# A selective-scan and FFN kernel: norm and Silu of z in one ScalarE operation ahead of the transpose, VectorE copying it out of PSUM, and every matmul placed by itself

## The chip, the core and the metric

The kernel runs on one core of a Trainium2 chip, all data in f32. The metric is the time of the device in microseconds (us), median of several runs. A core has five engines that run side by side, each through its own list of instructions in order, and wait for each other only by semaphores: PE (TensorE, matmuls and transposes), DVE (VectorE), ACT (ScalarE), POOL (GpSimd), and SP (SyncE), which here only issues DMAs.

## The reference, cut to what matters

```python
u     = silu(causal_conv4(in_proj_w @ ctx) + conv_b)          # (B, 512 channels, 512 steps)
dt_lo, Bm, Cm = split(x_proj_w @ u)                           # 16, 16 and 16 rows
delta = softplus(dt_proj_w @ dt_lo + dt_proj_b)
# for each step l, each channel e, each of 16 states n:
state = state * exp(-delta * exp(A_log)) + (delta * u) * Bm[n]
y     = sum_n(state * Cm[n]) + D * u
x     = x + transpose(y * silu(z))                            # z = layernorm(x), as (channel, step)
x     = x + layernorm(x) @ sum_r(factors[r]) / sqrt(8) + bias # over the 512 columns
```

Four batches, x of 512 x 512. z is the layernorm of x along x's last axis, and that same array is read as (channel, step) by the gate: row t of x is gate channel t. The product y * silu(z) is transposed back before it is added to x.

## The kernel before, in words

A batch has 16 states n and 4 channel tiles e of 128, so 64 **units**, k = 64 b + 4 n + e, 256 in all. A unit is one scan over the 512 steps: ACT makes `decay` = exp(delta * a) (L489, 8 buffers); PE transposes B times du for this n and e into one of 2 PSUM banks `dbu` (L718, from `bx_t`, which ACT makes once for each n, four operations, in `scale`, L478); DVE scans (L605, 5 buffers `state`); POOL multiplies by C's row (L410, 8 buffers `prod`); PE adds the product into the PSUM bank `acc[e]`, transposing it (L739, `add`, 4 units behind its own transposes). C's rows come by DMA: each batch's rows are stored to DRAM by SP and read back to all partitions in four groups (L370, L376). The four banks of `acc` begin with D * u (L729, `start_sums`), which for batches 1 to 3 waits for the `x1` of the batch before.

All other work is in **stages** (a kind, a batch b, a number j) that each engine does between its units. The order is written out by hand in the tables `PE_AT`, `ACT_AT`, `DVE_AT`, `POOL_AT`: a number is the unit of that batch behind which the stage stands in the engine's list (64 b is added to it; so -9 in batch 1's table is unit 55, and below 0 in all stands ahead of the first scan; PE has half steps, .5 being behind the unit's add). An engine waits in place for what a stage needs. The stages: `conv`, `tap`, `usilu`, `xproj`, `dt`, `soft`, `du`, `dut`, `bt` prepare the next batch (projection L759, taps L619, u L526, x_proj L769, delta L640, du transposed L794 and copied L559); `zstat`, `zrstd`, **`znorm`** (POOL, L431: z = (x - mean) * rstd, `zs`), **`zt`** (PE, L799, transposes `zs` into a `spare` PSUM bank) and **`zsilu`** (ACT, L538, Silu out of that bank back to `zs`) prepare the gate; `gate` (DVE L650, acc times zs) and `x1` (L654) close a batch; `x1t` (PE L810) and ACT's copy (L565) give `h_t`, and `ffn0` and `ffn` (PE L818) are its product with the summed factors, 16 matmuls of 128x512 in a batch, whose output DVE scales and adds (L678) and SP stores (L386). The last batch has its own order: its last four states run tile by tile (`KEEP`, `held_row`), from rows that ACT makes ahead (`hold`, L516), and its FFN is split into 12 early matmuls (`ffa`, L824) and 4 last (L827). The factors are summed by seven accumulating DMAs from POOL's queue (`factor`, L455). The two banks `spare` are shared by all the stages that `BANKS` lists; a stage waits until the stage before it in its bank is emptied. SP's list is fixed: for each batch the context of the batch after next, the C rows of the next, the stores of this one, then x of the batch after next (L391 to L398).

A Silu after an Exp or Ln needs another table (L528, L538, `ACT_TABLE_LOAD`); the Silus of z stand next to those of the next batch's u.

Of the kernel before, what the change touches and what calls it, by code (L numbers as in the profile page):

```python
# [38 lines left out]
ACT_AT = [
    dict(far=(-16, -13, -11), conv=(-15, -14, -12, -9), usilu=(-10, -8, -7, -6), xproj=(-5,), dt=(-4, -3, -2, 1),  # L40
         bt=(-1,), dut=(0, 1.01, 3.01, 3.02), zrstd=(14,), zsilu=(31, 31.01, 31.03, 31.05), x1t=(72, 85, 93, 100),
         rstd=(78.02,)),
    dict(conv=(-61, -49, -45, -41), usilu=(-32.98, -32.96, -32.94, -32.93), xproj=(-25,), bt=(-22,),
         dt=(-21, -20.99, -17, -6), dut=(-13, -12.99, -8, -3), zrstd=(20,), zsilu=(30, 30.01, 30.03, 30.05),
         x1t=(83, 85, 90, 99), rstd=(88,)),
    dict(conv=(-50, -49.99, -45, -39), usilu=(-33.98, -33.96, -33.94, -33.93), xproj=(-31,),
         dt=(-25, -13, -12.98, -5), dut=(-12.99, -9, -4.99, -1), bt=(-12.97,), zrstd=(17,),
         zsilu=(27, 27.01, 27.03, 27.05), x1t=(74, 81, 85, 97), rstd=(91,)),
    dict(conv=(-59, -49, -46, -42), usilu=(-36.98, -36.96, -36.94, -36.93), xproj=(-33,), dt=(-23, -18, -16, -4),
         dut=(-9, -3.99, -1, -0.99), bt=(-8,), zrstd=(18,), zsilu=(25, 25.01, 25.02, 25.03), hold=(38, 40, 47, 49),  # L50
         x1t=(62, 63, 63.01, 63.03), rstd=(63.02,)),
]
# [823 lines left out]
```

## Time and profile before

| | |
|---|---|
| median of 3 runs | 504.07 us (503.71 to 505.72) |
| profiled execution | 505.77 us, its span 504.0 us |
| granted TensorE clock, mean | 0.97 of 2.4 GHz |
| busy PE, POOL, DVE, ACT | 86%, 82%, 81%, 80% |
| instructions | 7607 |
| DMA | 37.30 MB, mean 74 GB/s |

The page's shares are of the whole span. In the views, a line such as L605 is one of kernel.py; "idle before" is the time that the engine stood still just ahead of the group's instructions, with the instruction that ended most of it behind the arrow; `x256` counts instructions. A matmul of 128x512 in f32 shows as two records, a transpose as one; the ends of PE's records are modelled, their starts are not. Windows are in us from the start of the span.

### The profile page before, as it was taken

How to read it: one execution, taken by the hardware profiler on the slowest of the kernel's cores; microseconds unless marked ns; L12 is line 12 of the kernel's file. 1: busy time of each engine (PE TensorE's matmuls, PEld its weight loads, DVE VectorE, ACT ScalarE, POOL GpSimd, SP SyncE). 2: the span in 40 equal slices, each digit the busy share in tenths (PEclk: the TensorE clock that was granted, in tenths of full speed). 3: DMA queues.
4: the chain of work that ended last, by engine and by line, in shares of the span. 5: the costliest groups of instructions: out<-in, count | busy, mean ns of one | idle time of the engine just before them, and what ended most of it. 6: DMA issues, size and time to landing. Idle time of an engine off the chain costs nothing. (4 is left out here: it accounts for less than half of the span.)

```text
span 504.0 us, 7607 instructions
## 1 busy us (share of the span) xinstructions
PE 434.0 (86%) x2640; PEld 312.1 (62%) x2640; DVE 410.4 (81%) x467; ACT 404.3 (80%) x659; POOL 412.5 (82%) x323
## 2 busy tenths in 40 slices
PE   8869869878787989999969776999988768999997
PEld 3238656656574666567748556646776757667763
DVE  2689987888999995669998986557999978569985
ACT  4779978999996879938996877697899978989400
POOL 0299999998985898859975898485999799959973
PEclk9968999999999999999997999899999989999999
DMA  8385064377065000028120000000542000010002
GB/s 288 128 336 85 1 125 68 101 169 167 4 166 83 2 0 2 21 74 318 50 85 1 2 1 1 0 28 35 170 188 86 1 0 1 21 43 22 2 1 83
DMA packets 13495, 37.30 MB, mean 74 GB/s; under 512 B 1601, under 2 KB 1729, under 8 KB 11409
## 3 DMA queue, kind: packets, MB, share of 16 engines
q1 hardware_dynamic: 9184, 28.84, 15.2%
q0 software_dynamic: 3696, 7.34, 9.0%
q10 hardware_dynamic: 576, 0.64, 0.4%
q8 instruction: 21, 0.34, 0.3%
q14 instruction: 18, 0.14, 0.1%
HBM read 32.49 MB, written 4.33 MB: 73 GB/s over the span
## 5 line engine op out<-in xcount | busy, mean ns | idle before, releaser
L410 POOL TENSOR_TENSOR prod<-state,c_row 128x512 f32<-128x512 f32 x256 | 326.9, 1378 | 58.1 <-DVE state L605 38.9
L605 DVE TENSOR_TENSOR_SCAN state<-decay,dbu 128x512 f32<-128x512 f32 x252 | 293.6, 1205 | 43.6 <-PE dbu L718 16.9
L489 ACT ACTIVATE decay<-delta,a_neg 128x512 f32<-128x512 f32 x256 | 170.2, 713 | 33.1 <-DVE state L605 32.7
L718 PE MATMUL dbu<-ident,bx_t 128*128 128x128 f32 x976 | 155.7, 283 | 39.7 <-ACT bx_t L478 19.2
L739 PE MATMUL acc<-ident,prod 128*128 128x128 f32 x1024 | 158.6, 278 | 14.6 <-POOL prod L410 11.8
L718 PEld LDWEIGHTS dbu<-ident,bx_t 128*128 128x128 f32 x976 | 111.2, 143 | 78.7 <-DVE state L605 36.2
L478 ACT ACTIVATE bx_t<-du_t,bt 128x512 f32<-128x512 f32 x236 | 150.5, 710 | 0.1
L739 PEld LDWEIGHTS acc<-ident,prod 128*128 128x128 f32 x1024 | 120.1, 143 | 30.2 <-POOL prod L410 24.8
L818 PE MATMUL spare<-w_ffn,h_t 128*128 128x512 f32 x96 | 43.4, 599 | 0.6 <-DVE delta L640 0.3
L431 POOL TENSOR_SCALAR zs<-xin,zmv,zrs 128x512 f32<-128x512 f32 x16 | 34.5, 2182 | 1.1 <-ACT zrs L535 1.0
L678 DVE SCALAR_TENSOR_TENSOR xin<-spare,xrs,xin 128x512 f32<-128x512 f32 x13 | 9.8, 750 | 25.2 <-PE spare L818 22.2
L818 PEld LDWEIGHTS spare<-w_ffn,h_t 128*128 128x128 f32 x96 | 17.4, 190 | 20.6 <-issue 18.7
L426 POOL TENSOR_TENSOR work<-delta,u 128x512 f32<-128x512 f32 x16 | 21.5, 1345 | 10.5 <-DVE delta L640 10.5
L619 DVE SCALAR_TENSOR_TENSOR work<-spare,chan,work 128x511 f32<-128x511 f32 (+2 forms) x36 | 25.9, 724 | 0.7 <-ACT work L498 0.7
L565 ACT COPY h_t<-spare 128x512 f32<-128x512 f32 x16 | 9.2, 577 | 21.0 <-PE spare L810 21.0
L759 PE MATMUL spare<-ctx_t,w_in 128*128 128x512 f32 x48 | 24.6, 638 | 0.6 <-ACT h_t L565 0.6
L729 PE MATMUL acc<-d_diag,u 128*128 128x128 f32 x128 | 18.8, 295 | 0.0
L729 PEld LDWEIGHTS acc<-d_diag,u 128*128 128x128 f32 x128 | 17.6, 212 | 0.5 <-issue 0.5
L769 PE MATMUL spare<-u,w_xp 128*48 128x512 f32 x32 | 15.3, 600 | 1.2 <-ACT u L526 1.2
L439 POOL TENSOR_TENSOR xin<-xin,bias_row 128x512 f32<-128x512 f32 x12 | 15.0, 1282 | 0.0
L538 ACT ACTIVATE zs<-spare 128x512 f32<-128x512 f32 x16 | 9.2, 596 | 6.4 <-PE spare L799 6.3
L785 PE MATMUL spare<-xdbl,w_dt 16*128 16x512 f32 x24 | 13.4, 638 | 0.9 <-ACT bt L550 0.9
(92 smaller groups left out, 341.2 us busy)
## 6 DMA issues: line engine op xcount, KB each, us to landing
c_row<-c_scratch SPq DMA_DIRECT2D x16, 1024.0 KB, 5.5
w_ffn<-factors POOLq DMA_DIRECT2D x7, 1024.0 KB, 9.3
xin<-x SPq DMA_DIRECT2D x4, 1024.0 KB, 6.6
out<-xin SPq DMA_DIRECT2D x16, 256.0 KB, 2.0
ctx_t<-ctxT SPq DMA_DIRECT2D x3, 512.0 KB, 3.7
w_ffn<-factors SPq DMA_DIRECT2D x1, 1024.0 KB, 10.0
ctx_t<-ctxT ACTq DMA_DIRECT2D x2, 256.0 KB, 4.0
w_in<-winT SPq DMA_DIRECT2D x2, 256.0 KB, 3.8
```

Of the source, the lines that this page charges most:

```text
L410: nc.gpsimd.tensor_tensor(prod[:, k % SPR], state[:, k % SST], c_row[:, n], ALU.mult).then_inc(multiplied, 1)
L426: nc.gpsimd.tensor_tensor(work[:, j], delta[:, b % 2, j], u[:, j], ALU.mult).then_inc(du_ready, 1)
L431: nc.gpsimd.tensor_scalar(zs[:, j], xin[:, b % 2, j], zmv[:, j, 0:1], zrs[:, j:j + 1], ALU.subtract, ALU.mult).then_inc(z_normed, 1)
L478: nc.scalar.activation(bx_t[:, r % SBX, t], du_t[:, b % 2, t], ACT.Copy, scale=bt[:, b % 2, t, DR + n:DR + n + 1]).then_inc(bx_ready, 1)
L489: nc.scalar.activation(decay[:, k % SDA], delta[:, b % 2, e], ACT.Exp, scale=a_neg[:, e, n:n + 1]).then_inc(decay_ready, 1)
L605: nc.vector.tensor_tensor_scan(state[:, k % SST], decay[:, k % SDA], bu[:, k] if k < ET else dbu[k % SDBU][:], 0.0, ALU.mult, ALU.add).the ...
L619: nc.vector.scalar_tensor_tensor(out=work[:, e, s:], in0=bank_of["conv", b, e][:, :L - s], scalar=taps[:, e, DC - 1 - s:DC - s], in1=work[ ...
L718: last = nc.tensor.transpose(dbu[k % SDBU][:, t * P:(t + 1) * P], row[:, t, e * P:(e + 1) * P], ident[:])
L729: last = nc.tensor.matmul(acc[e][:, t * P:(t + 1) * P], u[:, e, t * P:(t + 1) * P], d_diag[:, e], start=(t == 0), stop=False, skip_group_c ...
L739: last = nc.tensor.matmul(acc[e][:, t * P:(t + 1) * P], prod[:, k % SPR, t * P:(t + 1) * P], ident[:], start=False, stop=(n == NS - 1), is ...
L759: last = nc.tensor.matmul(bank[:], w_in[:, c, j * P:(j + 1) * P], ctx_t[:, c], start=(c == 0), stop=(c == KT - 1))
L818: last = nc.tensor.matmul(bank[:], h_t[:, j, c], w_ffn[:, c], start=(c == 0), stop=(c == ET - 1))
```

## The change

- `znorm` is gone from POOL. ACT's `zsilu` reads x itself and computes Silu(rstd * x - mean * rstd) in one activation, with a scale and a bias for each partition, into `zs`. A new DVE stage `zshift` makes -mean * rstd for the four tiles at once. `zt` on PE transposes the result, and a new DVE stage `zcopy`, four in a batch, copies it from PSUM into `zs`. So the order is Silu, transpose, copy, where it was norm, transpose, Silu.
- Finer placement: each matmul of `conv`, `xproj`, `wmean` and `ffn` has a place of its own (they stood in pairs or fours, `conv0`, `xproj0`, `ffn0`, `ffa` being their first parts). The products B times du of each state (`scale` and `hold`) become a stage `row` of ACT with a place for each state; which buffer a state uses stays as it was.
- All places are new, those of the other stages too, and the banks with them.

The diff, cut to its core:

```diff
 PE_AT = [
-    dict(conv0=(-17, -15, -13, -11), conv=(-16, -14, -12, -10), xproj0=(-9,), xproj=(-8,), dt=(-7, -6, -5, -3),
-         brow=(-4,), bt=(-2,), dut=(-1, 0.5, 1.51, 1.52), zt=(21, 25.5, 28, 28.01), x1t=(65, 79.5, 87.5, 95.51),
-         wmean=(80,), ffn0=(99, 100, 101, 102), ffn=(99.01, 100.01, 101.01, 102.01)),
...
-         bt=(-25.49,), dut=(-15.5, -14.5, -9, -4), zt=(16.5, 24, 26, 26.01), x1t=(78, 79, 84.5, 97.5),
-         ffn0=(99.5, 100.5, 100.52, 106.5), ffn=(99.51, 100.51, 100.53, 106.51)),
...
-         dut=(-17.5, -14.5, -7.5, -4.5), bt=(-16.5,), zt=(16.51, 21.5, 25, 25.5), x1t=(66.5, 68.5, 79, 94),
-         ffn0=(96, 96.02, 96.04, 96.06), ffn=(96.01, 96.03, 96.05, 103.5)),
...
-         dut=(-14.5, -7.5, -5.5, -4.5), bt=(-12.5,), zt=(13.5, 16, 19, 21), x1t=(56.5, 61.5, 66.5, 67.55),
-         ffa=(57.5, 59.5, 62.5, 62.51, 62.52, 64.5, 67.5, 67.51, 67.52, 67.53, 67.54, 67.56),
-         ffn=(67.57, 67.58, 67.59, 67.6)),
+    dict(conv=(-20, -19, -18, -17, -16, -15, -14, -13), xproj=(-12, -11, -10, -8), dt=(-7, -6, -5, -2), bt=(-4,),
+         brow=(-3,), dut=(-1, 0.52, 1.5, 1.51), zt=(37, 38.5, 38.51, 64), x1t=(66, 69, 69.5, 73),
+         wmean=(71.02, 71.03, 71.04, 71.05),
+         ffn=(74.5, 76.5, 76.51, 78.5, 83.5, 88.5, 88.51, 88.52, 97.5, 97.51, 97.52, 97.53, 98.5, 98.51, 115.5, 119.5)),
+    dict(conv=(-73, -63.5, -63.49, -63.47, -60.5, -60.49, -30.5, -30.49), xproj=(-24.5, -23, -22.99, -14.5),
+         dt=(-13, -12.99, -10, -8.5), bt=(-9,), dut=(-6.5, -5.5, -5, -4), zt=(38.5, 67.5, 67.51, 68.5),
+         x1t=(66.5, 69, 69.5, 70),
+         ffn=(75.5, 75.51, 75.52, 75.53, 76, 84.5, 84.51, 84.52, 88.5, 88.51, 88.52, 97.5, 106, 106.01, 106.02, 106.03)),
+    dict(conv=(-57, -56.99, -36, -35.99, -34.5, -34.49, -33, -32.99), xproj=(-21.5, -21.49, -21.48, -21.47),
+         bt=(-20,), dt=(-18, -14, -11, -8.49), dut=(-7, -6, -5.99, -5), zt=(44.5, 46.5, 67.5, 68.5),
+         x1t=(66.5, 66.51, 69, 70.5),
+         ffn=(76.5, 82.5, 82.51, 84.5, 92.5, 94.5, 94.51, 99.5, 102.5, 106.5, 106.51, 118.5, 129.5, 130.5, 130.51, 130.52)),
+    dict(conv=(-58.49, -58.48, -54.5, -54.49, -24, -23.99, -23.98, -23.97), xproj=(-13.5, -13.49, -13.48, -13.47),
+         bt=(-12,), dt=(-11.99, -11, -8.5, -8.49), dut=(-6.5, -5.5, -5.49, -4.5), zt=(59, 61, 62.5, 63.5),
+         x1t=(66.53, 67.5, 67.52, 67.54),
+         ffn=(67.51, 67.53, 67.55, 67.56, 67.57, 67.58, 67.59, 67.6, 67.61, 67.62, 67.63, 67.64, 67.65, 67.66, 67.67, 67.68)),
...
-         dut=(-9, -3.99, -1, -0.99), bt=(-8,), zrstd=(18,), zsilu=(25, 25.01, 25.02, 25.03), hold=(38, 40, 47, 49),
...
+    dict(far=(-16, -14, -12), conv=(-15, -13, -11, -9), usilu=(-10, -8, -7, -6), xproj=(-5,), dt=(-4, -3, -1, 0),
+         bt=(-2,), dut=(0.01, 1, 3, 4),
+         row=(None, 5, 5.01, 5.02, 9, 14, 17, 21, 25, 29, 32.02, 41.04, 41.06, 44, 50, 53), zrstd=(5.03,),
+         zsilu=(41, 41.01, 41.02, 41.03), x1t=(66.03, 69, 72, 79.01), rstd=(79,)),
+    dict(conv=(-63.98, -32, -31.99, -26), usilu=(-22.95, -22.93, -22.92, -22.91), zrstd=(-19.99,), xproj=(-12,),
+         dt=(-10.99, -10.98, -6.99, -3), bt=(-7,), dut=(-2.99, -1, -0.99, 1),
+         row=(2, 2.01, 2.02, 3, 11, 18, 22, 25, 29, 33, 37.01, 39.08, 42, 50.01, 54.01, 56.01),
+         zsilu=(39, 39.01, 39.02, 39.03), x1t=(67.03, 73, 75, 76.01), rstd=(92,)),
+    dict(conv=(-47, -30, -27, -26.98), usilu=(-24.96, -24.95, -24.94, -24.93), xproj=(-14,), bt=(-13.98,),
+         dt=(-10, -8, -6, -1), dut=(-0.99, 0, 0.01, 2),
+         row=(3, 3.01, 3.02, 4, 14, 17.01, 21, 25, 29, 33, 37, 41, 44, 50.01, 50.05, 52.01), zrstd=(49,),
+         zsilu=(50, 50.02, 50.03, 50.04), x1t=(66, 68, 70, 76), rstd=(101,)),
+    dict(conv=(-52, -47, -19, -17), usilu=(-13.94, -13.93, -13.92, -13.91), xproj=(-12,), bt=(-11.98,),
+         zrstd=(-11.97,), dt=(-11, -10.99, -6, -5.99), dut=(-4, -2, -1.99, -1),
+         row=(0, 0.01, 0.02, 3, 12.01, 17, 21, 26, 29, 33, 38, 41, 41.01, 41.02, 41.03, 45),
+         zsilu=(63, 63.01, 63.02, 63.03), x1t=(63.04, 63.05, 63.06, 63.07), rstd=(63.08,)),
...
+    dict(tap=(-22, -21, -20, -19, -18, -17, -16, -15, -14), dt=(-13, -12, -11, -7), soft=(-10, -8, -6, -2),
+         bu=(-9, -5, -4, -3), zstat=(2, 2.01, 2.02, 2.03), zshift=(5,), zcopy=(36.01, 37, 37.01, 64),
+         gate=(64.01, 67, 67.02, 70), x1=(64.02, 67.01, 67.03, 70.01), stats=(71, 71.01, 71.02, 71.03),
+         wmean=(71.04, 71.05, 71.06, 71.07), ffn=(90, 92, 97.01, 119.01)),
...
+         zstat=(-23, -22.99, -22.98, -22.97), dt=(-13, -12.99, -10.99, -8.99), zshift=(-12.98,),
+         soft=(-12, -11, -9, -7), zcopy=(40, 67, 67.01, 67.06), gate=(64, 67.02, 67.04, 68),
+         x1=(64.01, 67.03, 67.05, 68.01), stats=(74.01, 82, 82.01, 82.02), ffn=(86, 102, 103, 106.02)),
...
+         soft=(-16, -13, -10, -8), zstat=(9, 9.01, 9.02, 22.01), zshift=(42,), zcopy=(44, 50.04, 67, 67.03),
+         gate=(64, 64.02, 67.01, 68), x1=(64.01, 64.03, 67.02, 68.01), stats=(69, 82, 82.01, 93),
+         ffn=(94, 101, 127.02, 127.05)),
...
+         zstat=(-14, -13.99, -13.98, -13.97), dt=(-12, -11.98, -10, -9.99), zshift=(-11.99,),
+         soft=(-11, -10.99, -9, -8), zcopy=(59, 60, 61, 62), gate=(63, 63.03, 63.06, 63.08),
+         x1=(63.01, 63.04, 63.07, 63.09), part=(63.1, 63.11, 63.12, 63.13), stats=(63.14, 63.15, 63.16, 63.17),
+         ffn=(63.18, 63.19, 63.2, 63.21)),
...
-    dict(tap=(-11, -10, -9), du=(-8, -6, -4, -3), direct=(-7, -5, -2, -1), factor=(None, 2, 14, 25, 38, 49, 60, 70),
-         znorm=(9, 9.01, 12, 17), bias=(95, 95.01, 95.02, 95.03)),
...
+    dict(tap=(-12, -11, -10), factor=(None, -9, 2, 15, 28, 38, 50, 59), du=(-8, -6, -4, -3), direct=(-7, -5, -2, -1),
+         bias=(71, 90, 90.01, 95)),
+    dict(du=(-12, -11.99, -10, -8), bias=(74, 99, 99.01, 99.02)),
...
+    early += [(t, EA) for t in range(TT)]
...
-                elif kind == "znorm":
-                    pool.wait_ge(z_rstd, b + 1)
-                    if b and j == 0:
-                        pool.wait_ge(y_gated, ET * b)
-                    nc.gpsimd.tensor_scalar(zs[:, j], xin[:, b % 2, j], zmv[:, j, 0:1], zrs[:, j:j + 1], ALU.subtract,
-                                            ALU.mult).then_inc(z_normed, 1)
...
-            def scale(b, n):
-
-                r = NS * b + n
-                if n == (0 if b else 1):
-                    act.wait_ge(dut_ready, ET * (b + 1))
-                    act.wait_ge(bt_ready, b + 1)
-                if r > SBX:
-                    act.wait_ge(dbu_ready, row_end(r - SBX))
-                for t in range(TT):
-                    nc.scalar.activation(bx_t[:, r % SBX, t], du_t[:, b % 2, t], ACT.Copy,
...
+                elif kind == "row":
+                    r = NS * b + j
+                    if j == (0 if b else 1):
+                        act.wait_ge(dut_ready, ET * (b + 1))
+                        act.wait_ge(bt_ready, b + 1)
...
-                        nc.scalar.activation(held_row(j)[:, t], du_t[:, b % 2, t], ACT.Copy,
-                                             scale=bt[:, b % 2, t, DR + KEEP + j:DR + KEEP + j + 1]).then_inc(
-                                                 bx_held, 1)
+                        nc.scalar.activation(row_tiles(b, j)[:, t], du_t[:, b % 2, t], ACT.Copy,
+                                             scale=bt[:, b % 2, t, DR + j:DR + j + 1]).then_inc(bx_ready, 1)
...
-                    act.wait_ge(zt_done, k + 1)
-                    nc.scalar.activation(zs[:, j], bank_of["zt", b, j][:], ACT.Silu).then_inc(zs_ready, 1)
+                    act.wait_ge(z_shift, b + 1)
+                    if b and j == 0:
+                        act.wait_ge(y_gated, ET * b)
+                    nc.scalar.activation(zs[:, j], xin[:, b % 2, j], ACT.Silu, bias=zshift[:, j:j + 1],
+                                         scale=zrs[:, j:j + 1]).then_inc(z_gate, 1)
...
+                elif kind == "zshift":
+                    dve.wait_ge(z_rstd, b + 1)
+                    if b:
+                        dve.wait_ge(z_gate, ET * b)
+                    nc.vector.scalar_tensor_tensor(out=zshift[:], in0=zmv[:, :, 0], scalar=-1.0, in1=zrs[:],
+                                                   op0=ALU.mult, op1=ALU.mult).then_inc(z_shift, 1)
+                elif kind == "zcopy":
+                    dve.wait_ge(zt_done, k + 1)
+                    nc.vector.tensor_copy(zs[:, j], bank_of["zt", b, j][:]).then_inc(zs_ready, 1)
...
+                i, c = divmod(j, parts_of.get(kind, 1))
+                if kind == "ffn" and b == END:
+                    i, c = early[j]
+                k = ET * b + i
+                bank = bank_of[kind, b, i]
+                if c == 0 and bank_free.get((kind, b, i)):
+                    pe.wait_ge(*bank_free[kind, b, i])
...
-                    pe.wait_ge(z_normed, k + 1)
+                    pe.wait_ge(z_gate, k + 1)
...
-                elif kind in ("ffn0", "ffn") and b < END:
-                    if kind == "ffn0" and k == 0:
+                elif kind == "ffn":
+                    if k == 0 and c == 0:
                         pe.wait_ge(w_centred, ET)
-                    pe.wait_ge(ht_ready, ET * (b + 1))
-                    for c in range(2) if kind == "ffn0" else range(2, ET):
-                        last = nc.tensor.matmul(bank[:], h_t[:, j, c], w_ffn[:, c], start=(c == 0), stop=(c == ET - 1))
-                    if kind == "ffn":
+                    pe.wait_ge(ht_ready, ET * b + (ET if b < END else max(c, i - 1) + 1))
+                    last = nc.tensor.matmul(bank[:], h_t[:, i, c], w_ffn[:, c], start=(c == 0), stop=(c == ET - 1))
+                    if c == ET - 1:
                         last.then_inc(ffn_done, 1)
-                elif kind == "ffa":
-                    t, c = early[j]
-                    pe.wait_ge(ht_ready, ET * b + max(c, t - 1) + 1)
-                    nc.tensor.matmul(bank[:], h_t[:, t, c], w_ffn[:, c], start=(c == 0), stop=False)
-                elif kind == "ffn":
-                    pe.wait_ge(ht_ready, ET * NB)
```

## Rows read from the trace of the kernel before

**Rows 1.** The page, part 1: busy us and share of the span.
```profile
PE 434.0 (86%) x2640; PEld 312.1 (62%) x2640; DVE 410.4 (81%) x467; ACT 404.3 (80%) x659; POOL 412.5 (82%) x323
```

**Rows 2.** Windows view: stretch, its length, busy us (records), clock, DMA share.
```profile
28.10:136.60 108.50, 90.44 (x596) 68.47 (x596) 93.58 (x96) 99.81 (x165) 105.33 (x81) 0.96 0.46 111
136.60:255.60 119.00, 106.34 (x668) 76.61 (x668) 102.98 (x116) 99.61 (x165) 100.38 (x79) 1.00 0.26 76
255.60:381.00 125.40, 107.32 (x660) 79.85 (x660) 100.47 (x113) 101.18 (x167) 98.13 (x77) 0.95 0.14 52
381.00:487.40 106.40, 92.94 (x621) 71.80 (x622) 88.16 (x96) 85.16 (x137) 95.17 (x74) 0.98 0.06 21
```

**Rows 3.** Groups by line and form: busy us, mean ns, idle before and releasers.
```profile
L605 DVE TENSOR_TENSOR_SCAN state<-decay,dbu 128x512 f32<-128x512 f32 x252 | 293.6, 1205 | 43.6 <-PE dbu L718 16.9 <-ACT decay L489 13.5 <-issue 10.0
...
L818 PE MATMUL spare<-w_ffn,h_t 128*128 128x512 f32 x96 | 43.4, 599 | 0.6 <-DVE delta L640 0.3 <-ACT h_t L565 0.3
...
L678 DVE SCALAR_TENSOR_TENSOR xin<-spare,xrs,xin 128x512 f32<-128x512 f32 x13 | 9.8, 750 | 25.2 <-PE spare L818 22.2 <-PE spare L827 3.1
...
L605 DVE TENSOR_TENSOR_SCAN state<-decay,h_t 128x512 f32<-128x512 f32 x4 | 6.9, 1717 | 0.7 <-POOL h_t L423 0.7
```

**Rows 4.** PE timeline around the FFN of batch 2: start us, us, instructions.
```profile
433.74 12.26 PE L818 MATMUL spare<-w_ffn,h_t 128*128 128x512 f32 x28 [0.27 <-ACT h_t L565]
445.83 0.60 PE L739 MATMUL acc<-ident,prod 128*128 128x128 f32 x4
446.27 0.60 PE L718 MATMUL dbu<-ident,bx_t 128*128 128x128 f32 x4
```

**Rows 5.** DVE timeline, the same stretch.
```profile
437.45 0.75 DVE L678 SCALAR_TENSOR_TENSOR xin<-spare,xrs,xin 128x512 f32<-128x512 f32 x1 [2.53 <-PE spare L818]
...
446.96 3.44 DVE L605 TENSOR_TENSOR_SCAN state<-decay,dbu 128x512 f32<-128x512 f32 x3 [1.89 <-PE dbu L718]
```

**Rows 6.** Windows view of the three FFN bursts, columns as rows 2.
```profile
sum 41.90, PE 41.56 PEld 21.95 DVE 18.82 ACT 30.69 POOL 22.77; mean PE 13.85 PEld 7.32 DVE 6.27 ACT 10.23 POOL 7.59
```

**Rows 7.** Groups by line and form: POOL's norm, u's Silu, the gate, z's Silu.
```profile
L431 POOL TENSOR_SCALAR zs<-xin,zmv,zrs 128x512 f32<-128x512 f32 x16 | 34.5, 2182 | 1.1 <-ACT zrs L535 1.0
...
L526 ACT ACTIVATE u<-work,chan 128x512 f32<-128x512 f32 x16 | 11.2, 722 | 1.2 <-POOL work L418 0.8 <-DVE work L619 0.3
L650 DVE TENSOR_TENSOR acc<-acc,zs 128x512 f32<-128x512 f32 x16 | 11.0, 687 | 0.3 <-PE acc L739 0.2
...
L538 ACT ACTIVATE zs<-spare 128x512 f32<-128x512 f32 x16 | 9.2, 596 | 6.4 <-PE spare L799 6.3
```

**Rows 8.** Waits view: engine and line, waited for what, us, times, longest.
```profile
PE dbu L718 <- ACT bx_t L478: 19.2, 10, 4.3
```

**Rows 9.** DVE timeline of the tail: last scan and last outputs.
```profile
487.38 1.22 DVE L605 TENSOR_TENSOR_SCAN state<-decay,dbu 128x512 f32<-128x512 f32 x1 [2.03 <-issue]
...
499.06 2.47 DVE L678 SCALAR_TENSOR_TENSOR xin<-acc,xrs,xin 128x512 f32<-128x512 f32 x3
```

**Rows 10.** DVE timeline: the last output of batch 0.
```profile
221.78 0.75 DVE L678 SCALAR_TENSOR_TENSOR xin<-spare,xrs,xin 128x512 f32<-128x512 f32 x1 [1.76 <-PE spare L818]
```

**Rows 11.** SP queue timeline: c rows of batch 2 issued.
```profile
231.60 5.70 SPq L376 DMA_DIRECT2D c_row<-c_scratch  x3
```

**Rows 12.** The page, part 6: KB each, us from issue to landing (median).
```profile
c_row<-c_scratch SPq DMA_DIRECT2D x16, 1024.0 KB, 5.5
```

**Rows 13.** Windows view of L605 alone, from scan 104 to scan 128.
```profile
223.90:255.60 31.70, 27.57 (x25) 1.00 0.41 153
```

**Rows 14.** POOL timeline of the start.
```profile
24.47 1.27 POOL L426 TENSOR_TENSOR work<-delta,u 128x512 f32<-128x512 f32 x1 [8.12 <-DVE delta L640]
25.71 1.26 POOL L423 TENSOR_TENSOR h_t<-h_t,delta 128x512 f32<-128x512 f32 x1
...
28.18 2.19 POOL L423 TENSOR_TENSOR h_t<-h_t,delta 128x512 f32<-128x512 f32 x1
...
36.16 5.59 POOL L410 TENSOR_TENSOR prod<-state,c_row 128x512 f32<-128x512 f32 x3
```

More of the change, by code:

```diff
@@ L43 @@
[L43 to L48, printed above, removed]
@@ L715, in unit @@
                     pe.wait_ge(bu_ready, ET)
-                row = bx_t[:, (NS * b + n) % SBX] if k < UA else held_row(n - KEEP)
+                row = row_tiles(b, n)
                 for t in range(TT):
@@ L756, in stage @@
+                if kind == "ffn" and b == END:
+                    i, c = early[j]
+                k = ET * b + i
+                bank = bank_of[kind, b, i]
+                if c == 0 and bank_free.get((kind, b, i)):
+                    pe.wait_ge(*bank_free[kind, b, i])
+                if kind == "conv":
+                    if b == 0:
+                        pe.wait_ge(in_in[c], 16)
+                        pe.wait_ge(ctx_first[c], 16)
                     elif j == 0:
                         pe.wait_ge(ctx_in, 16 * b)
-                    for c in chunks:
-                        last = nc.tensor.matmul(bank[:], w_in[:, c, j * P:(j + 1) * P], ctx_t[:, c], start=(c == 0),
-                                                stop=(c == KT - 1))
@@ L761, in stage @@
-                    if kind == "conv":
+                    last = nc.tensor.matmul(bank[:], w_in[:, c, i * P:(i + 1) * P], ctx_t[:, c], start=(c == 0),
+                                            stop=(c == KT - 1))
+                    if c == KT - 1:
                         last.then_inc(projected, 1)
-                elif kind in ("xproj0", "xproj"):
-                    if b == 0:
+                elif kind == "xproj":
+                    if j == 0:
                         pe.wait_ge(xp_in, 16)
-                    split = 2 if b else EA
-                    for e in range(split) if kind == "xproj0" else range(split, ET):
-                        pe.wait_ge(u_ready, ET * b + e + 1)
-                        last = nc.tensor.matmul(bank[0:R, :], w_xp[:, e], u[:, e], start=(e == 0),
-                                                stop=(e == ET - 1))
-                    if kind == "xproj":
+                    pe.wait_ge(u_ready, ET * b + c + 1)
+                    last = nc.tensor.matmul(bank[0:R, :], w_xp[:, c], u[:, c], start=(c == 0), stop=(c == ET - 1))
+                    if c == ET - 1:
@@ L801, in stage @@
                 elif kind == "wmean":
-                    pe.wait_ge(const_set, 3)
-                    pe.wait_ge(f_in, 16 * (RANK - 1))
-                    for c in range(ET):
-                        last = nc.tensor.matmul(bank[:], mean_w[:], w_ffn[:, c], start=(c == 0), stop=(c == ET - 1))
-                    last.then_inc(w_averaged, 1)
+                    if c == 0:
+                        pe.wait_ge(const_set, 3)
+                        pe.wait_ge(f_in, 16 * (RANK - 1))
+                    last = nc.tensor.matmul(bank[:], mean_w[:], w_ffn[:, c], start=(c == 0), stop=(c == ET - 1))
+                    if c == ET - 1:
+                        last.then_inc(w_averaged, 1)
                 elif kind == "x1t":
```

132 lines of the change are left out of this document (49 added, 83 removed).

## The prediction

> **What bounds the kernel now.** I read the page's busy shares first [rows 1]: PE 86%, POOL 82%, DVE 81%, ACT 80%. Nobody is full and four engines are level, so this is not a kernel with one bound; it is a chain of 256 scans whose four engines wait for each other in turn. Next the windows view, cut at the starts of scans 0, 64, 128, 192 and 255 [rows 2]. The four batches take 108.5, 119.0, 125.4 and 106.4 us (459.3 together), behind a prologue of 28.1 and ahead of a tail of 16.6 us. In batch 0 POOL is busy 105.33 of 108.50 us: there it is the bound, with ACT (99.81) next. In batches 1 and 2 no engine passes 106.4 and 107.4 of 119 and 125.4: over 10% of each is waiting. DVE is busy 93.58 + 102.98 + 100.47 + 88.16 = 385.2 us of the loop's 459.3, or 84%.
>
> Where does the waiting lie? The groups of instructions [rows 3] show DVE idle 22.2 us before L678, waiting for PE's FFN product, besides 43.6 us before its scans. The PE timeline in batch 3, where batch 2's FFN stands [rows 4], shows one run of 28 records at L818, 12.26 us; the page counts 96 records for the 48 FFN matmuls of batches 0 to 2 [rows 3], so a matmul is two records and 12.26/14 = 0.88 us. DVE, beside it, does nothing but three outputs: 2.53 us idle before the first, 1.89 before the next scan [rows 5]. The three such bursts hold 41.9 us, of which DVE is busy 18.8 [rows 6]: 23.1 us idle.
>
> **The change, part by part**, against the profiled execution's 505.77 us (span 504.0 and 1.8 around it; the median of the runs is 504.07, 0.3% lower).
>
> *POOL loses the norm.* 16 instructions, 34.5 us busy [rows 7], so 2.1 us each. They count only where POOL is on the path. In batch 0, 4 x 2.1 = 8.3 us go, but ACT stands only 5.5 us lower, so about 5. In the others POOL is busy 100.4, 98.1 and 95.2 us, up to nine tenths of a batch: I take a quarter of 25 us, 7. Together **-12**; bounds 0 (never on the path) and -34.5.
>
> *The FFN matmuls are spread.* A bunch of n holds PE n x 0.88 us. The scan has one unit in hand (two dbu banks, scans 1.2 us), so only what exceeds about 1.1 us stalls it. A burst of 16 costs 14.0 - 1.1 = 12.9, three of them 38.7, of which DVE showed 23.1 as idle (0.6). The new table has, for batches 0 to 2, fours at 97.5 (b=0), 75.5 and 106 (b=1), threes at 88.5 (b=0), 84.5 and 88.5 (b=1), and five pairs; singles cost nothing, and batch 2's last four go to the tail. Three fours x 2.4 + three threes x 1.5 + five pairs x 0.6 = 14.7, times 0.6 = 9. So 23 becomes 9: **-14**. Bounds: -23 (all hidden), 0 (the idle time only moves).
>
> *Rows of B times du are placed by hand*, mostly four to eight units before their own, where `scale` made them at the unit. PE's wait for them is 19.2 us at L718 [rows 8]. The ACT work is the same, so only ordering is won: **-5**; bounds 0 and -19.
>
> *DVE gets 16 copies out of PSUM and 4 tiny shifts.* No such copy is in the trace; the nearest rows are DVE's gate, also one PSUM tile in and f32 out, 687 ns, and ACT's Silu out of a PSUM tile, 596 ns [rows 7]. I take 0.66: 10.6 us, plus 4 x 0.2. DVE is busy 84% of the loop, and many copies sit at the batch seams (places 64 and 67 to 67.06) among the gates that the next batch's sums wait for: half is on the path, **+5**; bounds 0 and +12. "VectorE: DVE Perf Modes" of the Trainium skill, section "Specifications", places VectorE nearer to SBUF and ScalarE nearer to PSUM: a rule against both moves, the copy's to VectorE and the Silu's to an SBUF source. The trace agrees in direction, and its rows already carry the size, so by page or row the sum stays.
>
> *Silu from SBUF with scale and bias.* Silu from PSUM took 596 ns; u's Silu, SBUF in with a pointer for the bias, 722 [rows 7]. 16 x 0.12 = 2 us on ACT, half on the path: **+1**; bounds 0 and +2. Table loads stay: the Silus of z and u still stand side by side in batches 0 to 2, and batch 3's pair of loads moves behind decay 255, where ACT waits anyway.
>
> *The tail grows.* Before, two gates of batch 3 (54, 59) and their transposes and matmuls lay among the last scans; the last output ended 14.1 us after the last scan started (487.38 to 501.53) [rows 9]. Now all gates stand at 63 or later, all 16 FFN matmuls at 67.51 or later, and three matmuls of batch 2's last tile at 130.5, ahead of the add of unit 255. Counting from the last scan's start T: product 254 is done at T+1.4 and its add, 0.44, at T+1.8, three matmuls T+4.4, transpose and last add T+5.3; DVE does six gate and x1 operations of 0.69 and two outputs of 0.75 to T+6.8, then the last gate and x1 to T+8.2; its transpose ends at T+8.7, 14 matmuls remain (12.0), T+20.7, last output T+21.5. That is 7.4 later: **+7.5**; bounds +4 (matmuls find gaps) and +9.
>
> *SP's queue.* The c rows of batch 2 stand behind the stores of batch 0. Now its last tile leaves DVE at place 119.01, not 102.01. Before, from that output's end (222.5) the queue took until 231.6 to issue the first c rows, and these 5.5 us to land [rows 10 to 12]: some 14.6 us. Behind a burst, from the start of scan 104 to that of scan 128, it took 31.7 us (the view counts 25, the last just beginning), 1.32 each [rows 13], so product 128 would be wanted about 9 x 1.32 + 1.3 = 13 us after: **+2**; bounds 0 and +5. x[2] and x[3] land before their statistics (137, 178).
>
> *Start.* DVE now has a tap of batch 1 ahead of scan 0, behind a matmul and an ACT scaling: scan 0 some 2 us later. POOL's first product waited for POOL's own eight operations until 36.16, eight us after scan 0 [rows 14], so nothing. The factor add at place -9 falls into POOL's 8.1 idle. Nothing either.
>
> Sum: -12 - 14 - 5 + 5 + 1 + 7.5 + 2 = -15.5, so 490.3 for a profiled execution, **488.5** for the median; I say 488. Check from the other side: DVE's loop work becomes 385.2 + 11.4 - 2.8 - 1.5 (two gates with x1, two outputs go to the tail) = 392; at a density of 0.90 for 0.84 the loop is 436, 23 less, and the tail gives 7.5 back: the same.
>
> **A rule that could turn it.** The four scans with two SBUF inputs (L605 from h_t) took 1717 ns in the mean against 1205 [rows 3], and of two like POOL products the one beside such a scan took 2.19, the other 1.26 us [rows 14]. The copies have one input, in PSUM, as the 252 quick scans have one of theirs, so I add nothing; were POOL held for each copy's 0.66 us, that would be 11 us on POOL and, by the share taken for the norm (a third), 4 us of time: 492. "SBUF — State Buffer" of the Trainium skill tells, section "SBUF: two separate sides", that a VectorE instruction in a two-port mode or with two SBUF inputs and a GpSimd one shut each other out for a whole instruction; by it the copies, reading PSUM, do not.
>
> **Rivals.**
> *Denser still (0.22).* If buffers suffice, the busiest engine (DVE, 392) could reach 0.94, a loop of 417, 42 less; minus the tail, 465 to 478. For it: POOL reached 0.97 in batch 0. Against: that was one engine alone; DVE, ACT and PE will now be close to each other, around 100 a batch.
> *Given back (0.07).* Idle time moves from bursts to seams: there the in-order DVE queue holds zcopy 1 and 2 before gates 1 and 2, each behind a PE transpose at 131.5. With 6 won by spreading and 4 by the norm: -6 - 4 - 5 + 5 + 1 + 7.5 + 2 = +0.5, no change (501.6 to 506.6).
> *Slower (0.12).* The spread matmuls each delay a scan. PE's part of a unit is two groups of four transposes, 0.44 us each by their starts [rows 4], 0.87, with one matmul 1.75, beyond a scan's 1.2. Where PE is already late and the bank in hand is empty, each of 48 FFN, 24 projection and 12 x_proj matmuls costs its excess of 0.5: 42 us in place of the 9 above, so 488 + 33 = 521. The point from which it decides: the cost of the matmuls must pass 9 + 15.5 + 2.5 = 27, that is 0.64 of all 84 late; at 0.8 of them it is 513. For it: PE is the busiest engine of batches 1 and 2 [rows 2]. Against: a unit has 459.3/256 = 1.8 us in the mean, and 1.75 fits.
> That the norm was hidden everywhere but in batch 0 costs 7 of the gain and lies inside the first case (495).
>
> **Numbers.** The forecast's own case, 478 to 501, has 0.59. What this kernel's measurement tells from no change is about 0.5%, 2.5 us. Faster 0.81, same 0.07, slower 0.12. The range 470 to 503 leaves out the slower case (0.12), the upper half of no change (0.03) and the lowest of the denser case (0.05).
>
> **What would show it.** Right: no L678-wait above 1 us in mid-batch, DVE about 420 us busy, POOL about 378, PE's longest FFN run 3.5 us, batches of about 104, 113, 118, 101 us, and 21 to 22 us from the last scan's start to the last output. Wrong: PE spare waits before scans of more than 45 us in all, POOL idle at scan 128 waiting for c rows over 5 us, copies above 0.8 us, or POOL products slowed beside them.

## The result and the profile after

The changed kernel takes 467.28 us (467.27 to 469.31, 4 runs) against 504.89 of the kernel before (4 runs): a ratio of 0.925, 95% interval 0.919 to 0.931. It is faster by 7.5%, more than twice the 3% that was forecast, and 2.7 us below the range.

The page of the changed kernel, parts 1 and 2 (busy us and shares; the span in 40 slices):

```profile
span 465.4 us, 7620 instructions
...
PE 428.9 (92%) x2640; PEld 305.8 (66%) x2640; DVE 421.8 (91%) x487; ACT 406.1 (87%) x659; POOL 378.9 (81%) x307
...
DVE  3589999999999998987999999999999999989982
```

Against [rows 1], POOL has 34 us less, DVE 11 more, PE 5 less, and ACT stays. The work is nearly the same; most of the waiting is gone. Its windows, cut as [rows 2] within 0.2 us of the starts of scans 0, 64, 128, 192 and 255 (length, busy us with records, clock, DMA share, GB/s):

```profile
0.00:32.10 32.10, 28.77 (x55) 10.51 (x56) 17.00 (x32) 19.20 (x29) 10.77 (x13) 0.86 0.81 243
32.10:134.40 102.30, 86.84 (x589) 65.99 (x588) 98.85 (x105) 99.69 (x165) 94.79 (x76) 0.98 0.48 115
134.40:242.90 108.50, 104.51 (x663) 75.59 (x662) 99.98 (x110) 101.51 (x165) 91.28 (x74) 1.00 0.15 45
242.90:352.90 110.00, 104.74 (x666) 76.78 (x665) 107.56 (x128) 99.81 (x164) 89.49 (x73) 0.98 0.22 87
352.90:441.50 88.60, 83.34 (x610) 67.12 (x609) 84.31 (x88) 82.93 (x134) 82.83 (x68) 1.00 0.05 19
441.50:465.40 23.90, 20.70 (x67) 9.81 (x65) 14.12 (x28) 2.94 (x6) 9.70 (x9) 1.00 0.18 67
```

The span fell by 38.6 us: the prologue grew by 4.0 (32.1 for 28.1), the loop fell by 49.9 (409.4 for 459.3), the tail grew by 7.3 (23.9 for 16.6). DVE is busy 98.85 + 99.98 + 107.56 + 84.31 = 390.7 of 409.4 us, 95%, where it was 84%. The groups (busy us, mean ns, idle before) that answer to [rows 3, 7], and two waits (us, times, longest):

```profile
L609 DVE TENSOR_TENSOR_SCAN state<-decay,dbu 128x512 f32<-128x512 f32 x252 | 290.8, 1203 | 15.1 <-ACT decay L486 8.1 <-issue 5.3 <-POOL prod L427 1.3
...
L541 ACT ACTIVATE zs<-xin,zshift,zrs 128x512 f32<-128x512 f32 x16 | 11.8, 806 | 0.1
...
L642 DVE COPY zs<-spare 128x512 f32<-128x512 f32 x16 | 10.6, 672 | 0.0
```

```profile
DVE xin L691 <- PE spare L823: 6.5, 1, 6.5
...
POOL prod L427 <- DMA c_row<-c_scratch: 1.2, 1, 1.2
```

DVE waited 43.6 us before its scans, now 15.1; 22.2 us for FFN outputs, now 6.5, all of it one wait in the tail. PE's longest run of FFN matmuls inside the loop is four of them:

```profile
312.17 3.60 PE L823 MATMUL spare<-w_ffn,h_t 128*128 128x512 f32 x8
```

### The profile page after: what moved, and what is told of

It is laid out like the page before. It is cut to its first block, busy times and chain, and to the rows that moved or that the text cites. A ratio compares the mean times of both kernels' runs of the same rounds, so it can differ in the third digit from the quotient of the medians.

```text
span 465.4 us, 7620 instructions
## 1 busy us (share of the span) xinstructions
PE 428.9 (92%) x2640; PEld 305.8 (66%) x2640; DVE 421.8 (91%) x487; ACT 406.1 (87%) x659; POOL 378.9 (81%) x307
## 4 chain that ended last, share of the span: by engine, by line
ACT 38%; PE 37%; DVE 8%; issue 5%; POOL 2%; DVEq 0%; ACTq 0%; POOLq 0%
ACT bx_t L516 17%; ACT decay L486 14%; PE dbu L728 12%; PE acc L749 9%; DVE state L609 5%; PE spare L823 5%; PE spare L767 2%; PE acc L823 2%; PE spare L790 2%; POOL prod L427 1%; PE spare L816 1%; PE acc L739 1%; ACT u L525 1%; ACT zs L541 1%; PE spare L775 1%
## 5 line engine op out<-in xcount | busy, mean ns | idle before, releaser
L427 POOL TENSOR_TENSOR prod<-state,c_row 128x512 f32<-128x512 f32 x256 | 323.7, 1358 | 45.7 <-DVE state L609 43.4
L609 DVE TENSOR_TENSOR_SCAN state<-decay,dbu 128x512 f32<-128x512 f32 x252 | 290.8, 1203 | 15.1 <-ACT decay L486 8.1
L749 PE MATMUL acc<-ident,prod 128*128 128x128 f32 x1024 | 156.7, 276 | 4.3 <-POOL prod L427 2.6
L516 ACT ACTIVATE bx_t<-du_t,bt 128x512 f32<-128x512 f32 x244 | 155.3, 715 | 1.1 <-PE dbu L728 0.8
L728 PEld LDWEIGHTS dbu<-ident,bx_t 128*128 128x128 f32 x976 | 109.3, 142 | 63.9 <-DVE state L609 33.3
L823 PE MATMUL spare<-w_ffn,h_t 128*128 128x512 f32 x104 | 49.8, 595 | 0.6 <-DVE work L623 0.6
L450 POOL TENSOR_TENSOR xin<-xin,bias_row 128x512 f32<-128x512 f32 x12 | 15.1, 1277 | 5.3 <-PE spare L816 5.0
L739 PE MATMUL acc<-d_diag,u 128*128 128x128 f32 x128 | 16.9, 275 | 0.0
L739 PEld LDWEIGHTS acc<-d_diag,u 128*128 128x128 f32 x128 | 15.6, 192 | 0.5 <-issue 0.5
L767 PEld LDWEIGHTS spare<-ctx_t,w_in 128*128 128x128 f32 x48 | 8.8, 206 | 9.5 <-issue 6.6
L558 ACT ACTIVATE work<-work 128x512 f32<-128x512 f32 x16 | 10.0, 624 | 4.2 <-DVE work L645 4.2
L790 PE MATMUL spare<-xdbl,w_dt 16*128 16x512 f32 x24 | 12.9, 630 | 0.6 <-ACT xdbl L551 0.3
```

The lines of the kernel that those rows point to most:

```text
L427: nc.gpsimd.tensor_tensor(prod[:, k % SPR], state[:, k % SST], c_row[:, n], ALU.mult).then_inc(multiplied, 1)
L516: nc.scalar.activation(row_tiles(b, j)[:, t], du_t[:, b % 2, t], ACT.Copy, scale=bt[:, b % 2, t, DR + j:DR + j + 1]).then_inc(bx_ready, 1)
L609: nc.vector.tensor_tensor_scan(state[:, k % SST], decay[:, k % SDA], bu[:, k] if k < ET else dbu[k % SDBU][:], 0.0, ALU.mult, ALU.add).the ...
L728: last = nc.tensor.transpose(dbu[k % SDBU][:, t * P:(t + 1) * P], row[:, t, e * P:(e + 1) * P], ident[:])
L739: last = nc.tensor.matmul(acc[e][:, t * P:(t + 1) * P], u[:, e, t * P:(t + 1) * P], d_diag[:, e], start=(t == 0), stop=False, skip_group_c ...
L749: last = nc.tensor.matmul(acc[e][:, t * P:(t + 1) * P], prod[:, k % SPR, t * P:(t + 1) * P], ident[:], start=False, stop=(n == NS - 1), is ...
```

## The experiments

Eleven kernels ran. In each diff the left side is the changed kernel unless another is named.

**The new z path alone, in the old order.** The kernel before with `znorm` taken out, Silu with scale and bias, `zshift` and `zcopy`; only z's own places moved. The diff is against the kernel before.

```diff
-    zt=(21, 25.5, 28, 28.01), ... znorm=(9, 9.01, 12, 17)
+    zt=(28, 28.5, 29, 29.01), ... zshift=(15,), zcopy=(28, 28.01, 29, 29.01)
```

> The kernel before with nothing but the new z path: Silu with scale and bias on ScalarE, transpose, copy by VectorE; all other places as before. Theory A: 504 - 12 + 5 + 1 = 498 us. Theory B: 485 us or less.

Measured: 499.52 us, ratio 0.989 (0.986 to 0.991). Theory A's number. In the old order the whole new z path, GpSimd's relief less the copies, is worth 6 us (a span of 497.7 for 504.0). How the 6 divide between the relief and the copies was not measured.

**The order alone, first attempt.** Norm on GpSimd and Silu out of PSUM in the new places, z's own places mine.

> The changed kernel's places and split matmuls with the old z path: norm on GpSimd, transpose, Silu out of PSUM (z's own places are mine, since they must fit the two spare banks). Theory A, the placement is the greater part: of the 37.6 us won, the norm's removal is worth 12 and the copies cost 5, so 467.3 + 8 = about 475 us. Theory B, the relief of GpSimd is the greater part: with 34.5 us of norm back the time is 490 us or more.

Measured: 535.53 us, ratio 1.057 (1.053 to 1.062), slower than the kernel before. Neither theory's number, and not a fair test: to fit the two spare banks I had spread z's Silus over several units, and Silu and Exp need different tables. Its table loads (count, busy us, mean ns):

```profile
L543 ACT ACT_TABLE_LOAD x10 | 12.8, 1283 | 0.2
...
L492 ACT ACT_TABLE_LOAD x10 | 12.8, 1283 | 0.2
```

In all it has 24 table loads more than the changed kernel, 31 us, and ACT is busy 434.9 us for 406.1. The loads are part of what it lost, and how much of the rest is the order can't be told from it. The old z path in the new order, placed fairly, was not run; the nearest is the next kernel, which still pays for the copies.

**The norm back on GpSimd, all else as changed.** One part undone; copies stay. In batch 2 its rstd (49 to 19), one statistic and the shift moved ahead with it.

```diff
+                elif kind == "znorm":      # POOL, places (9, 9.01, 12, 17), (13, 13.01, 14, 15), (20, 20.01, 22, 24), (10, 10.01, 10.02, 12)
+                    nc.gpsimd.tensor_scalar(zs[:, j], xin[:, b % 2, j], zmv[:, j, 0:1], zrs[:, j:j + 1], ...)
-                    nc.scalar.activation(zs[:, j], xin[:, b % 2, j], ACT.Silu, bias=zshift[:, j:j + 1], scale=zrs[:, j:j + 1])
+                    nc.scalar.activation(zs[:, j], zs[:, j], ACT.Silu)
```

> The changed kernel with one part undone: the norm is again made by GpSimd into zs at about its old places, ScalarE's Silu reads zs without scale and bias; transpose and copy stay. 16 x 2.08 = 33 us more on GpSimd, in pairs at most. If GpSimd's work counts only where it is the bound (forecast: 12 us), 479 us. If GpSimd's relief was needed for the dense order, most of the 33 shows: 490 us or more.

Measured: 498.07 us, ratio 0.984 (0.980 to 0.989): 31 us of GpSimd's 33.5 show. Where, is seen by setting the same units side by side. Scans 8 to 24 and 80 to 88, first in the changed kernel, then with the norm (length, then PE, PEld, DVE, ACT, POOL busy, clock, DMA share, GB/s):

```profile
49.70:68.60 18.90, 17.09 (x127) 13.28 (x125) 18.21 (x17) 18.70 (x31) 18.90 (x17) 1.00 0.34 60
166.00:175.30 9.30, 9.07 (x68) 7.20 (x67) 8.98 (x9) 9.30 (x16) 9.30 (x9) 1.00 0.01 3
```

```profile
49.80:78.00 28.20, 19.41 (x128) 16.45 (x127) 18.82 (x17) 19.22 (x32) 28.20 (x22) 0.88 0.28 46
174.10:190.80 16.70, 11.64 (x68) 9.14 (x67) 9.18 (x9) 10.59 (x18) 16.70 (x12) 0.80 0.01 1
```

In the changed kernel DVE, ACT and POOL are all full in these units. Four norms of 2.1 us stretch the first by 9.3 and the second by 7.4 us, and the scans behind them win back only 1.3 and 0.8 us. The same stretch, scans 8 to 24, in the kernel before and with the new z path alone in the old order:

```profile
47.30:75.00 27.70, 22.16 (x144) 16.02 (x141) 24.92 (x28) 24.33 (x42) 27.70 (x21) 1.00 0.42 78
```

```profile
46.50:71.50 25.00, 21.51 (x143) 15.99 (x141) 24.47 (x28) 24.32 (x41) 21.95 (x18) 1.00 0.45 88
```

There POOL was full as well, but taking its 8.3 us away won only 2.7: DVE, with the taps of batch 1 in these very units, was full next (24.47 of 25.00), and ACT beside it (24.32). The new order has those taps elsewhere. So here the relief is worth little without the placement, and the placement loses its gain without the relief.

**More work on GpSimd.** 128 small operations at the places of the norm.

```diff
+                elif kind == "filler":     # 16 times, 8 operations of 128x64 each
+                    nc.gpsimd.tensor_scalar(fill[:], xin[:, b % 2, j, h * 64:(h + 1) * 64], a_neg[:, j, 0:1], a_neg[:, j, 1:2], ...)
```

> The changed kernel with dummy work on GpSimd at the old places of the norm, 128 small tensor_scalar operations, 30 to 45 us in all, whose output nobody reads. Theory A: GpSimd has 50 us of room in the loop, so at most a third shows, up to 12 us (479). Theory B: most of it shows, 25 us or more (over 492).

Measured: 553.22 us, ratio 1.094 (1.090 to 1.099). The filler was larger than I had meant: 74.5 us busy and 11.6 idle before it, 86 in all, and 86 us is what the kernel lost.

```profile
L453 POOL TENSOR_SCALAR fill<-xin,a_neg 128x64 f32<-128x64 f32 x128 | 74.5, 582 | 11.6
```

GpSimd is idle a fifth of the time, and still work that is put into its dense units shows whole.

**Each copy made twice.**

```diff
+                    nc.vector.tensor_copy(zs[:, j], bank_of["zt", b, j][:]).then_inc(z_dup, 1)
+                    dve.wait_ge(z_dup, k + 1)
                     nc.vector.tensor_copy(zs[:, j], bank_of["zt", b, j][:]).then_inc(zs_ready, 1)
```

> The changed kernel with each of the 16 copies out of PSUM made twice (10.7 us more of VectorE work). VectorE was busy 95% of the loop. If it is now the bound, nearly all shows: 477 us. If half shows, as forecast for the first copy: 472.5 us.

Measured: 478.43 us, ratio 0.946 (0.943 to 0.949): 11.1 us for the second 11.1 us of copies. Taken together, VectorE is the bound where the copies stand. By batches it is less even: in batches 0 and 1 the five extra copies (3.3 us) made the loop 1.9 us longer, in batches 2 and 3 the eleven others (7.5 us) made it 9.1 longer.

**The FFN back in bursts.**

```diff
-         ffn=(74.5, 76.5, 76.51, 78.5, 83.5, 88.5, 88.51, 88.52, 97.5, 97.51, 97.52, 97.53, 98.5, 98.51, 115.5, 119.5)),
+         ffn=(99, 99.001, ..., 100, ..., 101, ..., 102, ...)),     # and so in batches 1 and 2, outputs with them, batch 2's bias and rstd too
```

> The changed kernel with the 16 FFN matmuls of batches 0 to 2 back in bursts of 16 (or 12 and 4) at the places of the kernel before, and their outputs with them. Forecast for the spreading: 14 us, less the 3 us that leave the tail: 478 us. If the dense kernel has no room left to catch up, each burst costs its 12.9 us whole less 15 of remaining bunches: 39 - 15 - 3, so 488 us.

Measured: 493.83 us, ratio 0.975 (0.969 to 0.981): 26.5 us more in the median, 22.9 to 27.8 by run. Scans 100 to 108, in the changed kernel and with the burst:

```profile
200.20:212.30 12.10, 11.79 (x74) 7.78 (x72) 9.53 (x10) 12.09 (x21) 9.95 (x8) 1.00 0.00 1
```

```profile
204.70:227.10 22.40, 22.32 (x105) 12.76 (x103) 12.04 (x12) 11.09 (x19) 8.83 (x7) 1.00 0.31 115
```

One burst costs 10.3 us there, and DVE's waits for FFN outputs rise from 6.5 to 33.7 us. The three batches that hold a burst are 9.8, 8.2 and 7.7 us longer, and the tail is 1.4 shorter. The profiled execution's other 3.3 us have nothing to do with bursts: they lie in scans 52 to 60 of batch 0, ahead of every place that was changed, under a lower granted clock (last section).

**Rows of B times du at their own units.**

```diff
-         row=(None, 5, 5.01, 5.02, 9, 14, 17, 21, 25, 29, 32.02, 41.04, 41.06, 44, 50, 53), zrstd=(5.03,),
+         row=(None, 5, 7, 11, 15, 19, 23, 27, 31, 35, 39, 43, 47, 51, 55, 59), zrstd=(5.03,),
```

> The changed kernel with each row of B times du made just ahead of its own unit, as before, where the table had it up to eight units early. Forecast for the placement of rows: 5 us, so 472 us. If the rows' places carry the density: 482 us or more.

Measured: 500.58 us, ratio 0.990 (0.983 to 0.996): 33 us more, where I had priced the rows' places at 5. No single stretch holds the loss; DVE's scans come late by 1 to 4 us in some fifteen of the 31 groups of eight, and POOL's waits for them rise from 43.4 to 69.7 us:

```profile
POOL prod L427 <- DVE state L609: 69.7, 49, 5.3
```

The granted clock is also lower than in the changed kernel (0.955 for 0.982 in the mean), and about 21 of the loop's 32 us fall in units that touch a stretch at 1.2 GHz. Which came first, the late rows or the clock, no run separates.

**Norm and bursts both undone.** Both edits above.

> norm_on_pool and ffn_in_bursts together. If each delay stays where it is made and none is shared, the two add: 467.3 + 31 + 26 = 524 us, above the kernel before. If one burst of waiting hides the other, under 510 us.

Measured: 524.41 us, ratio 1.038 (1.033 to 1.043). The two add to within 0.3 us (57.1 for 30.8 + 26.5), and the sum is 19 us above the kernel before. That need not be the new places' fault: this kernel also carries the copies (11 us) and a tail of 22.6 us for 16.6.

**Another end.** Since the tail had grown, I put the gates of batch 3 back among the last scans.

```diff
-         zsilu=(63, 63.01, 63.02, 63.03), x1t=(63.04, 63.05, 63.06, 63.07), rstd=(63.08,)),
+         zsilu=(47, 47.01, 47.02, 47.03), x1t=(62, 63.05, 63.06, 63.07), rstd=(63.08,)),
-         zcopy=(59, 60, 61, 62), gate=(63, 63.03, 63.06, 63.08),
+         zcopy=(50, 50.01, 51, 51.01), gate=(53, 58, 63, 63.08),
```

> The changed kernel with another end: batch 2's FFN one matmul every second unit and done by place 106.5, batch 3's Silu of z at 47 in place of 63, its copies at 50 and 51, the first two gates at 53 and 58, as before the change, with their transposes and five FFN matmuls among the last scans. The tail after the last scan's start should fall from 23.9 to about 17 us; the moved work returns to the loop where VectorE is full (2 gates, 2 sums, 1 output fewer or more: 3 us). So 463 us; if the table loads or bunches at 47 stall the scans, 467 or more.

Measured: 479.42 us, ratio 0.949 (0.944 to 0.954), 12 us slower than the changed kernel. The tail fell as meant, to 16.6 us, but batch 3 took 108.0 us for 88.6. ACT's and DVE's timelines show the first of it:

```profile
425.06 1.28 ACT L541 ACT_TABLE_LOAD   x1
426.36 2.93 ACT L541 ACTIVATE zs<-xin,zshift,zrs 128x512 f32<-128x512 f32 x4
429.31 1.28 ACT L544 ACT_TABLE_LOAD   x1
```

```profile
431.35 3.51 DVE L609 TENSOR_TENSOR_SCAN state<-decay,dbu 128x512 f32<-128x512 f32 x3 [4.36 <-ACT decay L486]
...
439.27 1.22 DVE L609 TENSOR_TENSOR_SCAN state<-decay,dbu 128x512 f32<-128x512 f32 x1 [3.23 <-issue]
...
445.16 0.70 DVE L663 TENSOR_TENSOR acc<-acc,zs 128x512 f32<-128x512 f32 x1 [1.25 <-PE acc L749]
```

5.5 us on ACT in one piece stop the scans for 4.4; my transposes among the units' own, with the granted clock at 0.51 from 434 to 440, stop them for 3.2 more; the gate at 53 waits for its sum. I changed the order of batch 2's FFN in the same kernel. By the starts of the scans, 5.1 of the 19.4 us were lost up to scan 236, where only that order and what hangs on it (statistics, biases, outputs) differ, and 14.3 behind it.

**The shift in four small operations.** The one operation for the four shifts of a batch took far longer than its four elements:

```profile
L638 DVE SCALAR_TENSOR_TENSOR zshift<-zmv,zrs x4: 944/1529/1785, 45.8 to 334.4; 128x4 f32<-128x4 f32 x4
```

```diff
-                    nc.vector.scalar_tensor_tensor(out=zshift[:], in0=zmv[:, :, 0], scalar=-1.0, in1=zrs[:], ...)
+                    for e in range(ET):
+                        nc.vector.tensor_scalar(zshift[:, e:e + 1], zmv[:, e, 0:1], zrs[:, e:e + 1], -1.0, ALU.mult, ALU.mult)
```

> The changed kernel with the shift -mean*rstd made as four tensor_scalar operations of one element, with one SBUF tensor and a pointer each, in place of one scalar_tensor_tensor of two SBUF tensors, which took 944 to 1785 ns for four elements. If the two tensors made it wait for GpSimd, the four take about 0.2 us each and 4 x (1.45 - 0.3 to 0.8) = 2.5 to 4.5 us go, since VectorE is the bound: 463 to 465 us. If small VectorE operations wait for GpSimd whatever their operands, each takes 0.5 to 1.5 us and the kernel is 5 us slower or more.

Measured: 465.73 us, ratio 0.9216 (0.9190 to 0.9243), 1.6 us below the changed kernel in the median; the intervals overlap, so this is a hint and no more. (All six runs, 465.18 to 466.37, lie below all four of the changed kernel, on another chip.) The operation's own rows leave no doubt:

```profile
L639 DVE TENSOR_SCALAR zshift<-zmv,zrs x16: 183/203/212, 46.0 to 332.9; 128x1 f32<-128x1 f32 x16
```

**That, and the first tap one unit later.**

```diff
-    dict(tap=(-65, -64, -63, -33, -32, ...
+    dict(tap=(-64, -63, -62, -33, -32, ...
```

> The kernel shift_alone_in with the three taps of batch 1's first tile one unit later (0, 1 and 2 in place of -1, 0 and 1), so that scan 0 waits for no tap. Scan 0 came 4.1 us later after the change (32.1 for 28.0). If that delay is on the path, 2 to 4 us less than shift_alone_in; if GpSimd's own eight operations still set its first product, no change.

Measured: 467.90 us, ratio 0.9276 (0.9242 to 0.9309), 2.2 us more than without it. Scan 0 starts 0.6 us sooner, at 31.8, but scan 8 at 52.3 for 49.3. PE's list has projections behind the last of the three taps; first without the move, then with it:

```profile
36.48 1.98 PE L769 MATMUL spare<-ctx_t,w_in 128*128 128x512 f32 x4 [1.00 <-DVE work L623]
```

```profile
40.67 3.78 PE L769 MATMUL spare<-ctx_t,w_in 128*128 128x512 f32 x4 [5.17 <-DVE work L623]
```

The tap ends later, PE stands idle for it for 5.2 us and then does the same matmuls in 3.78 us for 1.98, at a granted clock of 0.52 for 1.00, so the scans' transposes come 5 us late. The move made a delay of its own; whether the 4 us by which scan 0 came late held the loop stays open.

## Why the prediction was wrong

The direction and nearly every fact of the trace held; the size did not. The step that failed is the pricing of the loop: the terms for POOL (-12), for spreading (-14) and for the rows (-5) were each too small (undoing them one by one costs 31, 26.5 and 33), and so was the density of 0.90 in the check. Together they left a loop of 436 us, and it took 409.4.

- **The check from the other side failed at one number.** DVE's work in the loop was put at 392 us and is 390.7. The density, that is DVE's busy share of the loop, was put at 0.90 and is 0.954. 390.7/0.954 is 409; with 0.90 it was 436. The difference, 27 us, less the 4 by which the start grew, is about the miss of the profiled execution (467.27 for 490.3). The prediction gives no row for the 0.90: it is the value at which this check agrees with the sum, so it was no second source. The denser rival had 0.94, 417 and 465 to 478: that is what happened, and it had 0.22, of which only 0.05 lay below 470. Nearly half of the gap is in batch 3: 88.6 us for the 101 forecast.
- **"They count only where POOL is on the path ... ACT stands only 5.5 us lower, so about 5", in all -12.** In the old order the sum was right: the z path alone gave 6 us in all, as forecast (-12 + 5 + 1 = -6; its parts were not measured one by one). In the new order putting the norm back costs 31, which, less the copies' 11, is about 20 to set against the 6. I had taken the next engine's load from the old order, and the same change moved that load away (the taps of scans 8 to 24).
- **Spreading, -14.** Undoing it costs 26.5, or about 26 in the loop of the profiled execution without the 3.3 us that were no burst's, beyond its own upper bound of 23. The factor 0.6, taken from the kernel before, said that four tenths of a burst are won back by engines catching up; in the dense kernel next to nothing was won back: three bursts at 12.9 less the remaining bunches' 14.7 are 24, and the three batches grew by 25.7. A single burst cost 10.3 of the 12.9 that the text called its whole cost. The longest run was 3.60 us for 3.5 forecast.
- **Rows of B times du, -5.** Undoing costs 33, also beyond its bound, PE's wait of 19. "The ACT work is the same, so only ordering is won" undervalued the order of an engine that is 94% busy. Which of the rows' places carry it stays open, and so does the clock's share: by the mean clock (twice what it lacks of 1, times the span) that kernel spent 45 us at 1.2 GHz and the changed one 17. An estimate from these: had PE been the limit throughout, the clock itself would account for at most half the difference, 14 of the 33.
- **Copies, +5.** Size right (672 ns for 660), share wrong: a second set costs 11.1, all of it.
- **Silu, +1.** It took 806 ns, not 722, so 3.4 us more on ACT for 2. The SBUF source is the small part: with neither scale nor bias, as in the kernel with the norm back, it took 618 for PSUM's 596; the pointers are the rest. The shift, taken at 0.2 us, took 1.45: 5.8 us of DVE in all.
- **Tail, +7.5.** 7.3. The last output ended 462.99 - 441.57 = 21.4 us after the last scan's start, 21.5 forecast.
- **SP's queue, +2.** One wait of 1.2 us for c rows at scan 128.
- **Clock, no term.** By the same reckoning the kernel before spent some 30 us at 1.2 GHz (clock 0.97) and the changed one 17. The forecast has nothing for it; by the same estimate it is at most 7 of the 37.6, and no run separates it.
- **Start, nothing.** Scan 0 came 4 us late for 2 forecast, so the term is 4 or less and not nothing; moving the tap did not settle it.

The costs of single undoings, 31, 26.5 and 33 us, add to 90, and the first two were shown to add when undone together; all three parts together, with the copies' 11, the tail's 7 and the start's 4 against them, won only 37.6. So a part's price depends on the order around it, and what I summed were prices in the old one. The slower rival, each matmul delaying a scan, did not come: PE's units absorbed single matmuls. The copies did not slow GpSimd's products either (1358 ns mean, 1378 before).

## What to carry to other kernels

Where several engines stand at 80 to 90% and none is full, a change that unloads one and re-places the work of all is not the sum of its idle rows: set the new busy time of the fullest engine against a density that one stretch of the kernel already reaches (0.97 for POOL in batch 0 here), and give that case a large chance. Cut the trace into equal numbers of units and compare each stretch with its own floor; in a chain with small buffers most of a delay stays where it is made. In a dense order, work on an engine that is a fifth idle can still cost all of its time.
